# Decoder layer on eight cores: fp32 weights used where they land, the sink as a key row, and a two-term maximum

### Which function is being tuned?

```python
# x: (32, 100, 256), ctx: (32, 1444, 64)
qkv = layernorm(x) @ qkv_w.T + qkv_b            # 32 q heads, 8 kv heads of 64
q, k = rope(q), rope(k)
logits = q @ k.T / 8, causal, window of 128
m = max(logits)
e = exp(logits - m)
w = e / (sum(e) + exp(sink - m))                # one sink value per head
x = x + (w @ v) @ out_w.T + out_b

q = layernorm(x) @ Wq.T                         # cross attention, 16 heads of 16
k, v = split(ctx @ Wkv_expand.T)
x = x + softmax(causal(q @ k.T / 4)) @ v @ Wout.T

...                                             # x = x + ffn(layernorm(x)):
qx = fp8(xr / scale_x)                          # scale_x = row maximum of |xr| / 448
g, u = qlinear(qx, w_gate), qlinear(qx, w_up)   # weights rounded to fp8 in the same way, row by row
t = silu(g) * u
y = qlinear(fp8(t), w_down)
```

### Which lines change?

All projection weights are loaded as fp32 where they stay, without staging, and each projection is one fp32 matmul on fp32 activations. The copies of transposed activations out of PSUM are single ScalarE copies. Loads are put in another order: `x` first, then the first weight tile, then the constants, which have three semaphores in place of one. The sink becomes key row 100 of the scores (with a value row of zeros and a one in the denominator's column), added once as three bf16 rows; the maximum is two bf16 rows. In the rounding, ScalarE's absolute value no longer takes the row's factor, which VectorE now multiplies in.

```diff
-        wqk = [sb(f"wqk_{k}", [P, QUADS, CD, 256], F16) for k in ("hi", "lo")]
-        wo = [sb(f"wo_{k}", [P, 16, D], F16) for k in ("hi", "lo")]
+        wqk = sb("wqk", [P, QUADS, CD, 256], F32)
+        wo = sb("wo", [P, 16, D], F32)
...
 ORDER = (
-    (0, ('wload', 1)), (0, ('load',)), (0, ('zero',)), (0, ('ln', 1)), (0, ('wsplit', 1)), (0, ('nrm', 1)),
+    (0, ('load',)), (0, ('wload', 0)), (0, ('consts',)), (0, ('wload', 1)), (0, ('zero',)),
+    (0, ('wload', 2)), (0, ('wload', 3)), (1, ('load',)), (0, ('indices',)), (0, ('wload', 4)), (0, ('wload', 5)),
...
-            pe.wait_ge(const_ld, 16 * len(consts))
+            pe.wait_ge(id_ld, 2 * 16)
...
                 elif what == "qk":
                     if g == 0:
-                        pe.wait_ge(lo_done, split_at[unit[1]] + 1)
+                        pe.wait_ge(w_ld[unit[1]], 16)
                     for h in range(2):
                         for c in range(CD):
-                            ins = product(ps[:, 0, h * N:(h + 1) * N], lambda k: wqk[k][:, u, c, col:col + P],
-                                          lambda k: xT[1][k][:, c, :], HL, c == 0, c == CD - 1)
+                            ins = pe.matmul(out, wqk[:, u, c, h * P:(h + 1) * P], xT[1][:, c, :], start=(c == 0), stop=(c == CD - 1))
...
+                for c in range(n * j, n * j + n):
+                    ins = pe.matmul(tile(at, *t)[0:T, 0, 0:D], OT[kind][:, c, :], w[:, c, :], start=(c == 0),
+                                    stop=(last and c == n * j + n - 1))
...
-                elif what == "wsplit":
-                    dve.wait_ge(hi_done, split_at[n] + 1)
-                    dve.scalar_tensor_tensor(out=lo, in0=stage[stage_of(n)], scalar=WS, in1=hi, op0=ALU.mult,
-                                             op1=ALU.subtract).then_inc(lo_done, 1)
...
-                elif what == "OT":
-                    hi, lo = (OT[kind][k][:, n * j:n * (j + 1), :].rearrange("p c t -> p (c t)") for k in range(2))
-                    lo_of(at, unit, lo, ps[:, 0, 0:n * T], hi)
...
                 elif what == "mT":
-                    dve.scalar_tensor_tensor(out=rest, in0=ps[0:nh, 0, 0:T], scalar=-1.0, in1=m[0:nh, 0, :],
+                    dve.scalar_tensor_tensor(out=m[0:nh, 1, :], in0=ps[0:nh, 0, 0:T], scalar=-1.0, in1=m[0:nh, 0, :],
                                              op0=ALU.mult, op1=ALU.subtract).then_inc(free_sem(at, *unit), 1)
-                    step(dve.tensor_copy(m[0:nh, 1, :], rest))
-                    dve.tensor_tensor(m[0:nh, 2, :], rest, m[0:nh, 1, :], ALU.subtract).then_inc(mr_rdy[kind], 1)
-                    if kind == "a":
-                        dve.scalar_tensor_tensor(out=sm[b][:], in0=mx["a"][b][:], scalar=-scale, in1=sink_bc[:],
-                                                 op0=ALU.mult, op1=ALU.add).then_inc(sm_rdy, 1)
...
                 elif what == "V":
-                    if kind == "a":
-                        step(dve.tensor_tensor(den[:, j % 2].rearrange("p (k h) -> p k h", k=2), v[:, :, :, hd],
-                                                   es[b][:, 8 * j:8 * j + 8].rearrange("p (k h) -> p k h", k=2), ALU.add))
...
+                    step(dve.reciprocal(r, v[:, :, :, hd]))
...
                 elif what == "tq":
-                    wait_at(act, tk_rdy, g, G, b + 1)
-                    act.activation(tM, us, ACT.Abs, scale=kMt[:, b:b + 1]).then_inc(abs_rdy, 1)
+                    wait_at(act, t_rdy, g, G, b + 1)
+                    act.activation(tM, us, ACT.Abs, scale=2.0 ** 20).then_inc(abs_rdy, 1)
...
             def round_rows(g, job, x, k, m, s):
-                step(dve.tensor_scalar(m, m, SUB, None, ALU.max))
+                step(dve.tensor_scalar(m, m, k, SUB, ALU.mult, ALU.max))
```

More of the change, by code:

```diff
@@ L40 @@
 SLOTS = WIDE + NARROW
-STAGES = 12
+QP = 2 * QUADS
+TK = T + 1
+MAXR, SINKR = T, T + 2
 ZEROED = 3 + 1 + 3 * G
@@ L73 @@
+    (0, ('split', 3)), (0, ('kload',)), (0, ('wload', 11)), (0, ('qk', 5)), (0, ('split', 4)), (0, ('qk', 6)),
+    (0, ('v', 1)), (0, ('split', 5)), (0, ('qk', 7)), (0, ('mask rows', 0)), (0, ('qload', 0)), (0, ('split', 6)),
     (0, ('split', 7)), (0, ('qk', 8)), (0, ('qk', 9)), (1, ('xT', 1)), (0, ('scale rows', 0)), (0, ('M', 'a', 1, 0)),
     (0, ('qload', 1)), (0, ('cload',)), (0, ('split', 8)), (1, ('qk', 0)), (0, ('split', 9)), (0, ('qload', 2)),
-    (0, ('round rows', 0)), (0, ('wload', 13)), (0, ('qload', 3)), (1, ('qk', 1)), (0, ('wload', 14)),
@@ L76 @@
-    (0, ('M', 'a', 0, 0)), (1, ('v', 0)), (0, ('wload', 12)), (0, ('mask rows', 1)), (1, ('split', 0)),
[2 rows of a table removed]
+    (0, ('round rows', 0)), (0, ('qload', 3)), (1, ('qk', 1)), (0, ('M', 'a', 0, 0)), (1, ('v', 0)),
+    (0, ('mask rows', 1)), (1, ('split', 0)), (1, ('qk', 2)), (0, ('M', 'a', 0, 1)), (1, ('split', 1)),
+    (1, ('qk', 3)), (0, ('M', 'a', 1, 1)), (0, ('M', 'a', 0, 2)), (0, ('wload', 12)), (0, ('wload', 13)),
+    (0, ('wload', 14)), (0, ('wload', 15)), (0, ('ctxT',)), (0, ('M', 'a', 0, 3)), (0, ('turn rows', 0)),
@@ L93 @@
-    (1, ('split', 9)), (0, ('turn rows', 3)), (0, ('mask rows', 4)), (1, ('M', 'a', 1, 0)), (0, ('wsplit', 21)),
[2 rows of a table added]
+    (0, ('S', 'a', 1, 0)), (0, ('turn rows', 1)), (0, ('scale rows', 2)), (0, ('round rows', 2)),
+    (0, ('V', 'a', 0, 3)), (1, ('qload', 0)), (0, ('S', 'a', 1, 1)), (1, ('qk', 7)), (1, ('qload', 1)),
+    (0, ('OT', 'a', 0, 2)), (0, ('V', 'a', 1, 0)), (0, ('OT', 'a', 0, 3)), (1, ('split', 6)), (0, ('V', 'a', 1, 1)),
+    (1, ('split', 7)), (0, ('mask rows', 3)), (0, ('S', 'a', 1, 2)), (0, ('turn rows', 2)), (1, ('qk', 8)),
@@ L94 @@
+    (0, ('S', 'a', 1, 3)), (1, ('qk', 9)), (0, ('scale rows', 3)), (0, ('round rows', 3)), (1, ('kload',)),
+    (0, ('Y', 'a', 0, 0)), (0, ('Y', 'a', 0, 1)), (0, ('Y', 'a', 0, 2)), (0, ('Y', 'a', 0, 3)),
+    (0, ('OT', 'a', 1, 0)), (1, ('qload', 2)), (1, ('split', 8)), (0, ('V', 'a', 1, 2)), (0, ('OT', 'a', 1, 1)),
+    (0, ('V', 'a', 1, 3)), (1, ('split', 9)), (0, ('turn rows', 3)), (0, ('mask rows', 4)), (1, ('M', 'a', 1, 0)),
     (0, ('ln', 2, 0)), (0, ('xv', 0)), (0, ('OT', 'a', 1, 2)), (1, ('M', 'a', 1, 1)), (0, ('OT', 'a', 1, 3)),
@@ L96 @@
     (1, ('M', 'a', 0, 1)), (0, ('xk',)), (0, ('nrm', 2, 0)), (0, ('xkload',)), (1, ('M', 'a', 0, 2)),
[29 rows of a table removed]
[7 rows of a table added]
+    (0, ('turn rows', 5)), (0, ('mask rows', 6)), (0, ('S', 'c', 0, 0)), (0, ('scale rows', 6)),
[4 rows of a table added]
+    (1, ('S', 'a', 1, 2)), (0, ('turn rows', 6)), (0, ('scale rows', 7)), (0, ('round rows', 7)),
[19 rows of a table added]
 )
-NARROW_TILES = ("xT", "qk", "v", "mT", "OT", "Y", "ctxT", "xq", "xk", "xv", "qT", "tT", "D", "turn rows")
+NARROW_TILES = ("sink", "xT", "qk", "v", "mT", "OT", "Y", "ctxT", "xq", "xk", "xv", "qT", "tT", "D", "turn rows")
 WIDE_TILES = ("M", "S", "V", "G", "U", "count")
-HI_TILES = ("xT", "OT", "ctxT", "xq", "xk")
+HI_TILES = ("xq", "xk")
 def build(nc, io):
@@ L140, in build @@
         what = at[1][0]
+        if what == "Y" and at[1][3] > 0:
+            continue
         if what in WIDE_TILES:
@@ L187, in build @@
         id16 = sb("id16", [P, P], F16)
-        idb = sb("idb", [T + 3, T], BF16)
+        idb = sb("idb", [SINKR + 3, TK], BF16)
         maskM = sb("maskM", [T, 4 * T], BF16)
         half = sb("half", [T, G], F32)
-        MB = {"a": [sb(f"maskT_m{i}", [T + 3, NH * T], BF16) for i in range(2)]}
-        MB["c"] = [sb("maskT_mc", [T + 3, XH * T], BF16)] * 2
+        MB = {"a": [sb(f"maskT_m{i}", [SINKR + 3, NH * T], BF16) for i in range(2)]}
+        MB["c"] = [sb("maskT_mc", [SINKR, XH * T], BF16)] * 2
         X1 = [sb(f"X1_{i}", [T, G, D], F32) for i in range(2)]
@@ L212, in build @@
         X3 = [part_of(G * D).rearrange("p (b d) -> p b d", b=G) for i in range(2)]
-        xT = {n: [sb(f"xT{n}_{k}", [P, CD, N], F16) for k in ("hi", "lo")] for n in (1, 2)}
+        xT = {n: sb(f"xT{n}", [P, CD, N], F32) for n in (1, 2)}
         ROT = sb("rope", [P, 2 * 2 * 2 * N], F32)
@@ L260, in build @@
         XK = XKs[:].rearrange("p (k c h n) -> p k c h n", k=2, c=CD, h=XH // CD)
-        stage = [x[:].bitcast(F32)[:, 512 * k:512 * k + 512] for x in (QAs, XKs) for k in range(STAGES // 2)]
         wf = [FS[:, i * F:(i + 1) * F] for i in range(4)]
@@ L275, in build @@
         idxf = sb("idxf", [P, FC + CD], F32)
-        wr = sb("wr", [P, 2, 4], F32)
+        wr = sb("wr", [P, 2, 3], F32)
         first_act = sb("first_act", [1, 1], F32)
         wsb = FS[:, 4 * F:4 * F + 2 * P].rearrange("p (m n) -> p m n", m=2)
-        const_ld, later_ld, idx_ld = sem("const_ld"), sem("later_ld"), sem("idx_ld")
-        stage_ld = [sem(f"stage_ld{i}") for i in range(STAGES)]
-        hi_done, lo_done = sem("split_hi_done"), sem("split_lo_done")
+        id_ld, rope_ld, bias_ld = sem("id_ld"), sem("rope_table_ld"), sem("bias_ld")
+        later_ld, idx_ld, sink_ld = sem("later_ld"), sem("idx_ld"), sem("sink_rows_ld")
```

(180 more changed lines are left out.)

180 lines of the change are left out of this document (68 added, 112 removed), and 73 rows, old and new, of the table ORDER.

### What did one profiled run look like?

The page is one execution under the profiler, slowest core; times in us unless marked ns, Lnnn a source line. Parts: engine busy times, 40 slices in busy tenths (PEclk is TensorE's granted clock), DMA queues, the critical chain, the costliest instruction groups (busy, mean ns, idle before and its releaser), DMA issues.

```text
span 247.9 us, 4749 instructions; the slowest of 8 cores (245.3 to 248.0 us)
## 1 busy us (share of the span) xinstructions
PE 185.9 (75%) x1692; PEld 157.1 (63%) x1692; DVE 192.7 (78%) x437; ACT 107.0 (43%) x239; POOL 118.2 (48%) x124
## 2 busy tenths in 40 slices
PE   0057758579567999899988999999999896860703
PEld 0044636458456889698877889898978775740401
DVE  0386799798889698989998788643899798879581
ACT  3114445435246497846813564253331435322211
POOL 3146666893987987879470154332130335203000
PEclk9999578657899999999999999999999999975555
DMA  5976765644854147893411102000100000000000
GB/s 99 255 237 183 203 182 130 161 125 133 181 167 110 57 129 187 220 183 95 91 21 24 49 16 61 6 0 3 33 3 3 3 0 6 17 0 17 0 17 17
DMA packets 24416, 21.20 MB, mean 86 GB/s; under 512 B 16370, under 2 KB 20314, under 8 KB 24394
## 3 DMA queue, kind: packets, MB, share of 16 engines
q1 hardware_dynamic: 23850, 19.47, 30.0%
q0 software_dynamic: 544, 1.44, 2.5%
HBM read 15.88 MB, written 4.51 MB: 82 GB/s over the span
## 4 chain that ended last, share of the span: by engine, by line
DVE 46%; PE 26%; issue 12%; POOL 6%; ACT 6%; DMA 1%; SPq 1%; DVEq 0%; ACTq 0%; POOLq 0%
PE slot L591 7%; PE slot L520 4%; DVE rope L1219 3%; DVE row_max_a L1234 3%; DVE rope L1218 3%; POOL rope_sums L1009 2%; PE slot L744 2%; DVE attn_out L1272 2%; PE slot L572 2%; PE slot L564 2%; DVE attn_outT_lo L1106 2%; DVE wo_lo L1128 2%; DVE row_max_c L1234 2%; DVE ffn_rows L1088 2%; DVE wqk_lo L1128 2%
## 5 line engine op out<-in xcount | busy, mean ns | idle before, releaser
L520 PE MATMUL slot<-xT_hi,wqk_hi 128*128 128x200 f16 x80 | 24.7, 309 | 15.9 <-DVE wqk_lo L1128 8.2
L979 POOL TENSOR_TENSOR ffn_rows<-ffn_rows 128x512 f32<-128x512 f32 (+2 forms) x8 | 11.6, 1450 | 35.2 <-DVE ffn_rows L1088 35.2
L1009 POOL TENSOR_TENSOR rope_sums<-rope 128x200 f32<-128x200 f32 x20 | 20.4, 1018 | 13.9 <-DVE rope L1219 13.2
L591 PE MATMUL slot<-V,probs 100*100 100x68 f32 x256 | 25.0, 251 | 0.0
L520 PE MATMUL slot<-xT_hi,wqk_lo 128*128 128x200 f16 x80 | 25.0, 312 | 0.0
L520 PE MATMUL slot<-xT_lo,wqk_hi 128*128 128x200 f16 x80 | 24.9, 312 | 0.0
L591 PEld LDWEIGHTS slot<-V,probs 100*100 100x100 f32 x256 | 24.1, 168 | 0.9 <-issue 0.3
L520 PEld LDWEIGHTS slot<-xT_hi,wqk_hi 128*128 128x128 f16 x80 | 9.6, 121 | 19.2 <-issue 11.8
L996 POOL TENSOR_TENSOR rstd<-var_eps,half 100x1 f32<-100x1 f32 (+1 forms) x10 | 6.4, 635 | 27.3 <-DVE var_eps L1167 27.3
L885 ACT ACTIVATE probs<-slot 100x800 f32<-100x800 f32 x16 | 13.3, 834 | 11.5 <-PE slot L568 11.5
L544 PE MATMUL slot<-maskM,idb 100*100 100x400 bf16 x48 | 17.3, 360 | 0.9 <-DMA XK<-xsplit 0.5
(11 more groups left out here) (206 smaller groups left out, 593.0 us busy)
## 6 DMA issues: line engine op xcount, KB each, us to landing
rotated_qk<-split SPq DMA_DIRECT2D x20, 200.0 KB
QA<-rotated_qk SPq DMA_DIRECT2D x32, 100.0 KB, 3.2
XK<-in_woT SPq DMA_DIRECT2D x8, 256.0 KB, 3.3
QA<-in_wqkT SPq DMA_DIRECT2D x6, 256.0 KB, 7.6
maskT_m<-in_maskT SPq DMA_DIRECT2D x2, 625.0 KB
XK<-in_wqkT SPq DMA_DIRECT2D x4, 256.0 KB, 5.0
KA<-rotated_qk SPq DMA_DIRECT2D x8, 100.0 KB
ffn_rows<-in_w_down SPq DMA_DIRECT2D x2, 352.0 KB, 3.3
```

The lines of the kernel that those rows point to most:

```text
L520: ins = pe.matmul(out, a(x), b(y), start=(first and i == 0), stop=(last and i == len(pairs) - 1))
L591: ins = pe.matmul(tile(at, *t)[0:T, n // 4, (n % 4) * W:(n % 4) * W + W], PR[kind][:, p, n * T:(n + 1) * T], v, start=True, stop=True)
L979: pool.tensor_tensor(w, w, wf[2][0:rows, 0:m * cols], ALU.subtract).then_inc(row_sub, 1)
L1009: pool.tensor_tensor(rsum[:, k, 0, :], abcos[:, k, 0, :], ab[:, k, 1, :], ALU.subtract)
```

### How long did it take before?

| | |
|---|---|
| time, median of 3 runs | 253.92 us (250.29 to 265.8) |
| the profiled execution, time | 250.71 us |
| its span, slowest core | 247.9 us (cores 245.3 to 248.0) |
| PE busy | 185.9 us (75%) |
| DVE busy | 192.7 us (78%) |
| ACT busy | 107.0 us (43%) |
| POOL busy | 118.2 us (48%) |
| chain that ended last | DVE 46%, PE 26%, issue 12%, POOL 6%, ACT 6% |
| granted clock of the cores, mean | 0.887 to 0.915 |

### What was predicted before the run?

The prediction took VectorE's serial work to pace the kernel up to about 80 us, TensorE to bind until 200 us, then the feed-forward chain. Savings of 11 + 2 + 2 = 15 us off 251 to 254 us gave 237 us, range 228 to 249.

### Did it help?

Run time went up by 14.8%.

| | before | after |
|---|---|---|
| time, median of 10 runs | 250.60 us | 286.85 us (285.04 to 288.42) |
| ratio, 95% interval | | 1.148 (1.1435 to 1.1522), slower |
| profiled execution, its slowest span | 250.71, 247.9 us | 287.4, 285.6 us |
| PE busy | 185.9 us (75%) | 224.2 us (78%) |
| DVE busy | 192.7 us (78%) | 162.5 us (57%) |

A forecast was written before the change was run, and what follows sets the result against it.

The forecast's parts named there:

- One fp32 product costs what three fp16 ones cost: Projections on TensorE: 1.29 ns a column for one fp32 matmul, 1.28 ns for three fp16 ones, so TensorE's work stays.
- The middle stage: From 80 to 200 us, TensorE busy nine tenths at full clock: its work stays, 2 us of waits go.
- The early stage: Up to about 80 us, paced by VectorE's splits and rotation: 11 us of some 15 us come through.
- Its opening: First 8.55 us of waiting for constants: with x first and TensorE waiting for the identity alone, 3 us less.
- the 12 us of VectorE's rests: Up to about 80 us: rests of twelve query, key and value tiles and some of wo go, 0.82 to 0.88 us each.
- The last stage: Last 48 us, the feed-forward chain: ScalarE's absolute values run beside the reduction, 0.9 us each, about 2 us in all.
- The strongest way to a slower kernel: Projections: fp32 costs four fp16 passes, 14 us, plus 6 us from a lower early clock: 259 us; slower by over 2%: 0.08.

### Why was the prediction wrong?

The prediction was 237 us, faster; measured were 286.85 us against 250.60, 15% slower. The main cause is TensorE's clock: the fp32 projections on real data bring the granted clock of the dense stage from 1.00 to 0.81 on pairs of cores, and the time is that of the slowest core. With the same instructions on zero projection weights the clock is 1.00 again and the time 270.20 us, 16.7 us less. A stall of TensorE early in the list costs another 10.3 us: with zero weights and the unit that transposes the sinks moved to a later place, 259.90 us remain. Most of the last 9.3 us is the dense stage with its fp32 products, 6.7 us longer than before on the slowest core of that kernel; its first value product comes 2.5 us later than before, after a wait of 5.9 us for small transfers that queue behind weight loads.

**One fp32 product costs what three fp16 ones cost.** This step failed. The prediction divided 2.80 us by 32 fp32 value products of 68 columns, 1.29 ns a column. The 32 are records, and every fp32 product leaves two: there are 128 value products in the self attention (32 heads of 4 sequences), and the group's row in the page of before counts 256:

```profile
L591 PE MATMUL slot<-V,probs 100*100 100x68 f32 x256 | 25.0, 251 | 0.0
```

So one costs 175 ns, 2.57 ns a column at that width, where an fp16 column costs 0.43. At 256 columns the changed kernel shows 434 ns a product, four times the 109 ns of fp16. The Trainium skill's page "FP8 and Floating Point Precision", section "TensorE Precision Notes", states four passes for true fp32; the trace agrees at 256 columns.

**The middle stage keeps TensorE's work as it was, and loses 2 us of waits.** On an undisturbed core the stretch from the first value product to the last of the cross attention grew from 133.6 to 140.3 us, by 6.7 us. From 120 to 200 us TensorE is now busy 79.79 of 80 us, 76.56 before, and VectorE 48.70 instead of 61.61: the waits went, as forecast, and the passes took more than they gave. With the output projection alone put back to three fp16 products the stretch took 133.1 us on such a core.

**Nothing in the prediction's sum lets the clock fall in the dense stage.** This was the largest miss: the spans of the same program were 262.1 us on a core granted 1.00 there and 285.6 us on one granted 0.81. It is not a matter of gaps: with every fp16 product of the projections of the kernel before issued twice, TensorE was busy 97 to 99.7% of most stretches of 20 us on one core, no core had a mean clock under 0.913, and the clock of those stretches was 1.00. The Trainium skill, page "TensorE: Matmul & The Clock Gate", Part 1, tells of a peak-current limit of 13/16 of the clock that depends on the data and that zero operands don't trip. The 0.81 and the run with zero weights agree. The page has the whole die of four cores fall together, and names dense matmuls on three of its cores as the trigger; here pairs of cores fell, and eight cores of dense fp16 projections stayed up but for a stretch of 20 us at 0.94 on four of them. The measurement decides. What in the fp32 projections trips it was not tried, and neither was the changed kernel with all of them put back to fp16, so that it is their type is argued from the kernel with doubled fp16 products; putting back the output projection alone (275.95 us) left the clock at 0.81.

**The early stage gives 11 us.** It lost 7 us: the first value product came at 88.7 us instead of 81.9. Its opening came as forecast: with `x` loaded first TensorE's first instruction starts at 8.8 to 9.3 us instead of 13.4, for which the prediction had 3 us. But it counted the 12 us of VectorE's rests that go, and overlooked a new wait in the diff: the unit that transposes the sinks stands directly behind the second query and key unit, and TensorE, which takes its units in order, stood there 12.5 to 14.9 us until the mask tables had landed. On top, the rows of maxima queued behind 1.6 MB of weights and landed after 5.1 us instead of 1.9, and TensorE waited 6.0 us for them. With the sink unit late, the first value product came at 79.5 us on the fastest core, only 2.4 us earlier than before. So with VectorE's rests gone something else sets the pace. On the chain of that core it is most of all the writes of rotated tiles to memory, two of them of 7.3 and 8.0 us; no run shortened them, so this part is read from the chain and not shown.

**The last stage gives 2 us by ScalarE's absolute values running beside the reduction.** It gave nothing: 33.1 us from the last cross attention value product to the end, 32.5 before. ScalarE's operation did start with the reduction, but in the last round the distance from the reduction's start to the product with the factor was 2.91 us (236.44 to 239.35) and is 2.72 us (274.07 to 276.79). VectorE's two operations on the output rows, 0.48 and 0.42 us, lay beside ScalarE's before, and now stand alone on the chain.

**The strongest way to a slower kernel**, four passes instead of three and 259 us, had the right price of a wide product and the wrong place of the loss: the fourth pass cost 6 us, when it was added to the kernel before in fp16, rather than 14, and the lower clock that it feared in the early stage, at 6 us, came in the dense one, at 16.7 us. Its sum is off as well: 14 and 6 us on 237 make 257 us.

### What carries over to other kernels?

- Before a duration is divided by a count, count the products in the source: in this trace an fp32 product is two records. With 256 columns an fp32 product took 434 ns against 109 ns in fp16, so a split in three fp16 products is cheaper by a quarter on TensorE; what it costs the other engines comes on top.
- Where TensorE binds and all eight cores run, the granted clock is part of the price of a product. Look at it core by core: a full-clock core beside one at 0.81 tells which part of a loss is the clock, and a run on zero data tells whether it hangs on the data.
- A unit put early in a list that all engines walk in order holds each of them to its slowest input. Look up when the load that it waits for lands, and whether the semaphore that it waits for counts loads that it doesn't read: the transpose of the sinks waited for mask tables.
- A small transfer that TensorE waits for should not be issued behind large loads that nobody needs yet: with the second half of the output weights loaded later, the rows of maxima landed after 2.4 us instead of 5.1.

### What did the runs show of the hardware that was not expected?

- The granted clock of 0.81 came on pairs of neighbouring cores, in changing combinations from run to run, and held from about 100 to 200 us; at 0.81 it was 8.40 to 8.46 us from the start of the output projection's 32 records to the next instruction, instead of 6.91 to 6.95.
- fp16 projections on real data, six passes deep on eight cores, ran at 1.00 for nearly all of the dense stage (0.94 on four cores from 100 to 120 us, 0.91 on two from 140 to 160 us, where TensorE had gaps); fp32 projections on real data didn't, and fp32 projections on zero weights did.
- Two rows of 6.2 KB took 5.1 us to land behind 1.6 MB of other loads. TensorE waited 6.0 us for them, and the 3.7 us after that ran at a granted clock of 0.50.
- An fp32 product of 68 columns took 175 ns, 2.57 ns a column, and one of 256 columns 434 ns, 1.70 ns a column: the narrow one is dearer by the column.
